# A fused decoder layer: the low parts of the expert weights' chunks are subtracted on GpSimd instead of VectorE

## The chip, the core and the metric

The kernel runs on one core of a Trainium2 chip. The metric is the time of one execution on the device, in microseconds (us). A core has five engines that run side by side, each through its own list of instructions in order, and wait for one another through semaphores: TensorE (PE: matrix products, with its weight loads on a row of their own, PEld), VectorE (DVE), ScalarE (ACT), GpSimd (POOL) and SyncE (SP, which here only issues transfers). Data lie in the on-chip memory SBUF, products land in PSUM, and transfers (DMA) move data between SBUF and the main memory HBM.

## The reference

The layer works on 1024 tokens of width 256 (16 batches of 64). It has three parts, each added to its input and layer-normalised: a linear attention with 16 heads of 128, a cross attention over a context, and a mixture of 8 experts of which each token takes two.

```
qkv = silu(x @ w_qkv);  q, k, v = split(qkv)          # 16 heads of 128
o = lightning_attention(q, k, v, slope)               # decayed, causal inside a batch
o = o * rsqrt(mean(o*o) + 1e-6) * rms_weight
x = layernorm(x + (sigmoid(x @ w_gate) * o) @ w_out)
x = layernorm(x + cross_attention(x, ctx) @ Wc.T + bc)
for e in range(8):                                    # experts
    h = silu(x @ w1[e].T) * (x @ w3[e].T)
    out += combine[:, e] * (h @ w2[e].T)
x = layernorm(x + out)
```

## The kernel before

All large products are made with operands split in two: a value is rounded to a shorter format (fp32r) for its high part, and what the rounding dropped, value minus high part, is its low part. A product is then low times high, high times low and high times high, three passes on TensorE.

The first stage, some 300 us long, is the linear attention. Its heads are taken in 8 pairs (`PAIRS`), and a pair in four steps: head 0 or 1 of the pair, first or second half of the tokens. So there are 32 steps; step `n` belongs to pair `it = n // 4` and is its step `s = n % 4`. Below, the steps of a pair are called first to fourth (`s` from 0 to 3). In each step TensorE projects q, k and the gate for step `n` (line 1223) and does the scores (line 1249) and the attention product (line 1260) for step `n - 1`. In the first two steps of a pair it also projects the values (line 1235, two parts into one PSUM bank, each copied out by ScalarE before the next may start) and multiplies the gated output of the pair before with the output weights (line 1275). So these two steps are about twice as long as the other two.

VectorE works one step behind: in step `n` it masks the scores (`pT`, line 859), takes the low part of the gated output (`go_l`, line 875), gates the attention output (`go`, line 866), adds the output products to a sum (line 883, first and second steps), and splits the coming weights: `w_h` and `w_l` (lines 821 and 823) in the first and third step, `wv_h` and `wv_l` (829, 831) in the fourth, where also the output weights are scaled (`wo_h`, `wo_l`, lines 922 and 927). ScalarE copies q, k, v out of PSUM, squares the attention output (`o_sq`, line 525) and makes the gated output's high part. GpSimd adds the squares (line 705), one instruction of 128x512 for a step, in a loop over the pairs.

Beside this, the stage splits the weights of all 8 experts for the last stage. They are cut in 30 chunks of 128x1162 (`CHUNKS`, `CHUNK`). A chunk goes through one chain, in two sets of buffers that take turns: SyncE loads it (`wf_raw`, line 346), ScalarE rounds it (`wf_h`, line 538, the last thing in its step), VectorE subtracts (`wf_l`, line 913), and SyncE stores both parts to HBM (lines 351 and 357). `SKEW = 2`: in step `n` ScalarE rounds chunk `n - 2`, and VectorE subtracts chunk `n - 3` as one of the last things of its step. SyncE issues everything in one written order. In step `n` it waits for the subtraction of chunk `n - 3`, stores its low part, and issues at once the load of chunk `n - 1` into the buffer that this frees; behind that come the step's other loads and fills and the store of the high part. ScalarE needs chunk `n - 1` at the end of step `n + 1`, and what it does next, the copies of q and v of step `n + 2`, stands behind that in its list.

The second stage is the cross attention, whose buffers take the place of the chunks' buffers, and the third the experts, whose weights are loaded from the stored parts. The diff touches the end of the first stage and the wait ahead of the second, nothing behind.

## Time and profile before

| what | value |
|---|---|
| time of a run, median of 3 | 568.88 us (568.77 to 570.24) |
| the profiled execution: its own time, and its span | 570.67 us, 568.9 us |
| PE busy, share of the span | 513.4 us, 90% |
| DVE busy | 316.7 us, 56% |
| ACT busy | 224.9 us, 40% |
| POOL busy | 111.2 us, 20% |
| mean granted TensorE clock | 0.959 of full speed |
| chain of waits that ended last, by engine | PE 70%, DVE 11%, issue 6%, DMA 6%, ACT 3% |

The profile is one execution taken by the hardware profiler. A busy share is a mean over three stages with different limits, so what a change is worth is read in the stage that it touches, from the waits there. The chain that ended last follows the end of the program back to what released each instruction; the share of an engine in it is time that this engine's work (or the transfer) stood on the path. An engine that is idle part of the time can still be late at the one place where another waits.

### The profile page before, as it was taken

How to read it: one execution, taken by the hardware profiler on the slowest of the kernel's cores; microseconds unless marked ns; L12 is line 12 of the kernel's file. 1: busy time of each engine (PE TensorE's matmuls, PEld its weight loads, DVE VectorE, ACT ScalarE, POOL GpSimd, SP SyncE). 2: the span in 40 equal slices, each digit the busy share in tenths (PEclk: the TensorE clock that was granted, in tenths of full speed). 3: DMA queues.
4: the chain of work that ended last, by engine and by line, in shares of the span. 5: the costliest groups of instructions: out<-in, count | busy, mean ns of one | idle time of the engine just before them, and what ended most of it. 6: DMA issues, size and time to landing. Idle time of an engine off the chain costs nothing.

```text
span 568.9 us, 11646 instructions
## 1 busy us (share of the span) xinstructions
PE 513.4 (90%) x4024; PEld 461.3 (81%) x4025; DVE 316.7 (56%) x622; ACT 224.9 (40%) x405; POOL 111.2 (20%) x159
## 2 busy tenths in 40 slices
PE   7999995999999999999979888997799999999920
PEld 7889895888888897888968666786799999999920
DVE  5374771674855748557474588746243344434346
ACT  4454542463454644546452365520222332222200
POOL 2010210210202112021022344663000000000264
PEclk9999997999999999999998999998799999999975
DMA  6537699795989997989883888111017588882133
GB/s 217 182 106 211 205 327 326 215 324 173 263 259 357 361 372 239 399 288 331 300 305 146 311 315 314 63 48 65 20 38 274 180 320 316 330 334 76 51 97 121
DMA packets 61051, 130.55 MB, mean 229 GB/s; under 512 B 11488, under 2 KB 35680, under 8 KB 61024
## 3 DMA queue, kind: packets, MB, share of 16 engines
q1 hardware_dynamic: 53440, 120.62, 61.2%
q10 hardware_dynamic: 6048, 5.38, 2.9%
q0 software_dynamic: 1536, 4.20, 2.3%
q8 instruction: 16, 0.26, 0.2%
q14 instruction: 11, 0.09, 0.0%
HBM read 72.92 MB, written 53.00 MB: 221 GB/s over the span
## 4 chain that ended last, share of the span: by engine, by line
PE 70%; DVE 11%; issue 6%; DMA 6%; ACT 3%; SPq 2%; POOL 2%; DVEq 0%; POOLq 0%; ACTq 0%
PE ps_qkgv L1223 16%; PE ps_qkgv L1470 14%; PE ps_y L1275 8%; PE ps_y L1495 8%; PE ps_qkgv L1235 7%; DMA wf_raw<-in_wf 4%; PE ps_o L1260 4%; DVE wf_l L913 2%; PE ps_s L1249 2%; PE ps_y L1360 2%; PE ps_s L1509 1%; PE ps_y L1207 1%; POOL v_all L768 1%; PE ps_y L1392 1%; SPq L351 1%
## 5 line engine op out<-in xcount | busy, mean ns | idle before, releaser
L705 POOL TENSOR_TENSOR sq_acc<-sq_acc,o_sq 128x512 f32<-128x512 f32 x30 | 44.8, 1492 | 229.5 <-ACT o_sq L525 220.1
L1223 PE MATMUL ps_qkgv<-xh,w_l 128*128 128x512 f32 x192 | 65.7, 423 | 0.0
L1223 PE MATMUL ps_qkgv<-xh,w_h 128*128 128x512 f32 x192 | 59.6, 391 | 1.1 <-ACT w_h L487 1.1
L1223 PE MATMUL ps_qkgv<-xl,w_h 128*128 128x512 f32 x192 | 59.9, 393 | 0.0
L913 DVE TENSOR_TENSOR wf_l<-wf_raw,wf_h 128x1162 fp32r<-128x1162 f32 x30 | 55.1, 1836 | 0.0
L866 DVE SCALAR_TENSOR_TENSOR go<-tg,ps_o 128x512 f32<-128x512 f32 x32 | 22.0, 688 | 56.6 <-issue 34.4
L538 ACT ACTIVATE wf_h<-wf_raw 128x1162 fp32r<-128x1162 f32 x30 | 35.3, 1176 | 34.3 <-DMA wf_raw<-in_wf 34.0
L883 DVE TENSOR_TENSOR acc<-acc,ps_y 128x512 f32<-128x512 f32 x32 | 21.9, 687 | 43.4 <-PE ps_y L1275 43.4
L1223 PEld LDWEIGHTS ps_qkgv<-xh,w_h 128*128 128x128 f32 x192 | 36.0, 188 | 9.6 <-ACT w_h L487 1.3
L1470 PE MATMUL ps_qkgv<-w_l,xt_h 128*128 x160 | 41.3, 340 | 2.2 <-DVE xt_l L1162 2.2
L1158 DVE TENSOR_TENSOR hid<-act_h,ps_qkgv 128x352 f32<-128x352 f32 x40 | 20.9, 522 | 40.0 <-ACT act_h L643 40.0
L1223 PEld LDWEIGHTS ps_qkgv<-xl,w_h 128*128 128x128 f32 x192 | 36.0, 188 | 8.1
L1470 PE MATMUL ps_qkgv<-w_h,xt_h 128*128 x160 | 39.5, 329 | 0.0
L1470 PE MATMUL ps_qkgv<-w_h,xt_l 128*128 x160 | 39.5, 329 | 0.0
L1260 PEld LDWEIGHTS ps_o<-pT,v 128*128 128x128 f32 x256 | 33.0, 197 | 5.5 <-DVE pT L859 4.6
L1260 PE MATMUL ps_o<-pT,v 128*128 128x128 f32 x256 | 35.2, 282 | 2.0 <-DVE pT L859 2.0
L643 ACT ACTIVATE act_h<-ps_qkgv 128x352 f32<-128x352 f32 x40 | 18.6, 465 | 45.7 <-PE ps_qkgv L1470 45.7
L1223 PEld LDWEIGHTS ps_qkgv<-xh,w_l 128*128 128x128 f32 x192 | 30.3, 189 | 3.6 <-DVE w_l L836 0.2
L859 DVE TENSOR_TENSOR pT<-ps_s,decay 128x512 f32<-128x512 f32 x32 | 21.9, 685 | 20.3 <-PE ps_s L1249 20.0
L658 ACT ACTIVATE hidT_h<-ps_s 128x512 fp32r<-128x512 f32 x20 | 12.0, 598 | 53.3 <-PE ps_o L1509 53.3
L1235 PE MATMUL ps_qkgv<-wv_l,xh 128*128 128x256 f32 x128 | 26.6, 290 | 7.0 <-ACT v L498 6.8
L525 ACT ACTIVATE o_sq<-ps_o 128x512 f32<-128x512 f32 x31 | 18.6, 599 | 33.5 <-DVE go L866 33.5
(221 smaller groups left out, 1125.6 us busy)
## 6 DMA issues: line engine op xcount, KB each, us to landing
wf_raw<-in_wf SPq DMA_DIRECT2D x30, 581.0 KB, 6.0
wf_hi<-wf_h SPq DMA_DIRECT2D x30, 581.0 KB, 7.1
wf_lo<-wf_l SPq DMA_DIRECT2D x30, 581.0 KB, 3.4
w_h<-wf_hi SPq DMA_DIRECT2D x32, 544.0 KB, 5.8
w_l<-wf_lo SPq DMA_DIRECT2D x32, 544.0 KB, 9.3
x_sorted<-zero SPq DMA_DIRECT2D x8, 1024.0 KB, 7.8
w_raw<-in_wa SPq DMA_DIRECT2D x16, 384.0 KB, 6.5
y_sorted<-zero SPq DMA_DIRECT2D x3, 1024.0 KB, 9.2
```

Source lines behind the costliest of these rows:

```text
L538: nc.scalar.activation(wf_h[par][:, :], wf_raw[par][:, :], ACT.Copy).then_inc(s_wfh, 1)
L705: nc.gpsimd.tensor_tensor(half, half, o_sq[s % 2][:, :], ALU.add).then_inc(s_sqa, 1)
L859: nc.vector.tensor_tensor(pT[s % 2][:, :].rearrange("p (j i) -> p j i", j=TH), ps_s[:, :].rearrange("p (j i) -> p j i", j=TH), head.to_bro ...
L866: nc.vector.scalar_tensor_tensor(out=go[s % 2][:, :], in0=tg[s % 2][:, :], scalar=1.0, in1=ps_o[:, :], op0=ALU.add, op1=ALU.mult).then_inc ...
L883: nc.vector.tensor_tensor(part, part, ps_y[b][:, :], ALU.add).then_inc(s_ya[b], 1)
L913: nc.vector.tensor_tensor(wf_l[par][:, :], wf_raw[par][:, :], wf_h[par][:, :], ALU.subtract).then_inc(s_wfl, 1)
L1223: ins = mm(bank[:, :], w[:, k, which, :], x[:, k, toks], start=(i == 0), stop=(i == len(passes) - 1))
L1235: ins = mm(ps_v[:, 2 * j * D:2 * (j + 1) * D], x[:, k, t0:t0 + P], w[:, k, :], start=(i == 0), stop=(i == len(passes) - 1))
L1260: ins = mm(ps_o[:, t], v_sb[c][:, j, a, :], pT[s % 2][:, t], start=True, stop=True)
L1275: ins = mm(ps_y[b][:, t * HID:(t + 1) * HID], g[:, t0:t0 + P], w[:, a, :], start=(n == 0), stop=(n == len(passes) - 1))
L1470: ins = mm(sc_all[:, 2 * c + g, 0:HB], x[par][:, k, :], w[:, bass.ds(at, 1), col:col + HB].rearrange("p a n -> p (a n)"), start=(n == 0), ...
L1495: ins = mm(ps_x[:, 0:HID], x[nxt][:, k, :], w[:, bass.ds(at1, 1), col:col + HID].rearrange("p a n -> p (a n)"), start=(n == 0), stop=(n == ...
```

## The change

VectorE's function `chunk_low` and its two calls are taken away. A function of the same name stands now in GpSimd's list, and is called for chunk `n - 2` right behind the sum of squares of step `n`, 30 times in all. GpSimd's loop over the pairs is written out for that. The squares of step `n` are made by ScalarE in step `n + 1`, so a chunk is subtracted in the same step as before, though at another place in it. VectorE's wait for the stores of the second set of buffers is moved ahead of the second stage, to where it waits for the first set's. What SyncE and ScalarE do is unchanged, and so are all semaphores and counts.

```
-            for s in range(4):
-                add_squares(s, s)
-            with pool.Fori(1, PAIRS) as it:
-                for s in range(4):
-                    add_squares(4 * it + s, s)
+            def chunk_low(c):
+
+                pool.wait_ge(s_wfh, c + 1)
+                if c >= 2:
+                    pool.wait_ge(s_stl[c % 2], 16 * (c // 2))
+                nc.gpsimd.tensor_tensor(wf_l[c % 2][:, :], wf_raw[c % 2][:, :], wf_h[c % 2][:, :],
+                                        ALU.subtract).then_inc(s_wfl, 1)
+
+            for n in range(STEPS):
+                add_squares(n, n % 4)
+                if n >= SKEW:
+                    chunk_low(n - SKEW)
...
-            def chunk_low(it, s):
-
-
-                c, back = 4 * it + s - SKEW - 1, (s - SKEW - 1) // 2
-                par = (s - SKEW - 1) % 2
-                dve.wait_ge(s_wfh, c + 1)
-                if not isinstance(c, int) or c >= 2:
-                    dve.wait_ge(s_stl[par], 16 * (2 * it + back))
-                nc.vector.tensor_tensor(wf_l[par][:, :], wf_raw[par][:, :], wf_h[par][:, :],
-                                        ALU.subtract).then_inc(s_wfl, 1)
-
...
-                    if not (first and s <= SKEW):
-                        chunk_low(it, s)
...
-            chunk_low(PAIRS, 0)
             add_out(PAIRS - 1, 0)
...
-            dve.wait_ge(s_sth[0], 16 * (CHUNKS // 2))
-            dve.wait_ge(s_stl[0], 16 * (CHUNKS // 2))
+            for b in range(2):
+                dve.wait_ge(s_sth[b], 16 * (CHUNKS // 2))
+                dve.wait_ge(s_stl[b], 16 * (CHUNKS // 2))
```

VectorE's list in the third and fourth step of a pair, before (the loop's body; what follows the tile's name is its shape, and the brackets hold the semaphores waited for):

```order
L866 SCALAR_TENSOR_TENSOR go<-tg,ps_o 128x512 [waits g_ready,o_done,y1_done]
L820 ISA [waits g_projected]
L821 CAST w_h<-w_raw 128x768 [waits w0_loaded]
L822 REGISTER_ALU
L823 TENSOR_TENSOR w_l<-w_raw,w_h 128x768 [waits hi_made]
L913 TENSOR_TENSOR wf_l<-wf_raw,wf_h 128x1162 [waits chunk_low_stored1,chunk_high_made]
L851 REGISTER_ALU
L859 ISA [waits o_done,scores_done]
L859 TENSOR_TENSOR pT<-ps_s,decay 128x512
L875 TENSOR_TENSOR go_l<-go,go_h 128x512 [waits go_high_made]
L866 SCALAR_TENSOR_TENSOR go<-tg,ps_o 128x512 [waits g_ready,o_done]
```

The same place with the change (lines behind the diff's first part are 7 higher):

```order
L873 SCALAR_TENSOR_TENSOR go<-tg,ps_o 128x512 [waits g_ready,o_done,y1_done]
L827 ISA [waits g_projected]
L828 CAST w_h<-w_raw 128x768 [waits w0_loaded]
L829 REGISTER_ALU
L830 TENSOR_TENSOR w_l<-w_raw,w_h 128x768 [waits hi_made]
L858 REGISTER_ALU
L866 ISA [waits o_done,scores_done]
L866 TENSOR_TENSOR pT<-ps_s,decay 128x512
L882 TENSOR_TENSOR go_l<-go,go_h 128x512 [waits go_high_made]
L873 SCALAR_TENSOR_TENSOR go<-tg,ps_o 128x512 [waits g_ready,o_done]
```

The subtraction of the chunk no longer stands between the split of the weights and the next step's mask.

GpSimd's list before, one turn of its loop, which is a pair:

```order
L704 REGISTER_ALU [waits o_squared]
L705 TENSOR_TENSOR sq_acc<-sq_acc,o_sq 128x512 [waits squares_added]
L700 REGISTER_ALU
L705 TENSOR_TENSOR sq_acc<-sq_acc,o_sq 128x512 [waits squares_added,o_squared]
L700 REGISTER_ALU
L705 TENSOR_TENSOR sq_acc<-sq_acc,o_sq 128x512 [waits squares_added,o_squared]
```

GpSimd's list with the change, two steps of a pair:

```order
L705 TENSOR_TENSOR sq_acc<-sq_acc,o_sq 128x512 [waits squares_added,o_squared]
L712 TENSOR_TENSOR wf_l<-wf_raw,wf_h 128x1162 [waits chunk_low_stored0,chunk_high_made]
L705 TENSOR_TENSOR sq_acc<-sq_acc,o_sq 128x512 [waits squares_added,o_squared]
L712 TENSOR_TENSOR wf_l<-wf_raw,wf_h 128x1162 [waits chunk_low_stored1,chunk_high_made]
```

Each sum of squares is now followed by a subtraction of 128x1162, which starts when the sum is through.

## Rows read from the trace of the kernel before

**Rows 1.** Costliest groups: line, engine, tiles, count | busy us, mean ns | idle before
```profile
L705 POOL TENSOR_TENSOR sq_acc<-sq_acc,o_sq 128x512 f32<-128x512 f32 x30 | 44.8, 1492 | 229.5 <-ACT o_sq L525 220.1
L913 DVE TENSOR_TENSOR wf_l<-wf_raw,wf_h 128x1162 fp32r<-128x1162 f32 x30 | 55.1, 1836 | 0.0
```

**Rows 2.** Who waited for whom: us in total, times, longest us
```profile
ACT wf_h L538 <- DMA wf_raw<-in_wf: 34.0, 17, 10.3
...
SPq L357 <- DVE wf_l L913: 152.2, 28, 11.8
```

**Rows 3.** The chain that ended last, in time: start us, us, what
```profile
67.59 2.46 DVE wf_l L913
70.44 5.06 DMA wf_raw<-in_wf
...
95.54 2.93 PE ps_qkgv L1235 x12
...
110.72 2.46 DVE wf_l L913
113.56 5.74 DMA wf_raw<-in_wf
...
254.53 1.32 DVE wf_l L913
```

**Rows 4.** Timeline, sixth pair's second and third step: start us, us, engine, idle before
```profile
209.60 1.30 POOL L705 TENSOR_TENSOR sq_acc<-sq_acc,o_sq 128x512 f32<-128x512 f32 x1 [10.35 <-ACT o_sq L525]
...
212.94 1.36 DVE L913 TENSOR_TENSOR wf_l<-wf_raw,wf_h 128x1162 fp32r<-128x1162 f32 x1
...
218.05 0.96 DVE L823 TENSOR_TENSOR w_l<-w_raw,w_h 128x768 fp32r<-128x768 f32 x1
...
218.26 1.89 POOL L705 TENSOR_TENSOR sq_acc<-sq_acc,o_sq 128x512 f32<-128x512 f32 x1 [7.35 <-ACT o_sq L525]
...
218.93 2.45 DVE L913 TENSOR_TENSOR wf_l<-wf_raw,wf_h 128x1162 fp32r<-128x1162 f32 x1
...
221.30 0.68 DVE L859 TENSOR_TENSOR pT<-ps_s,decay 128x512 f32<-128x512 f32 x1
...
221.77 0.43 SPq L346 DMA_DIRECT2D wf_raw<-in_wf  x1
...
222.03 0.97 PEld L1260 LDWEIGHTS ps_o<-pT,v 128*128 128x128 f32 x8 [0.76 <-DVE pT L859]
```

**Rows 5.** Timeline of ScalarE and TensorE at the start of the seventh pair
```profile
227.25 1.18 ACT L538 ACTIVATE wf_h<-wf_raw 128x1162 fp32r<-128x1162 f32 x1 [1.70 <-DMA wf_raw<-in_wf]
...
228.80 0.59 ACT L498 ACTIVATE v<-ps_qkgv 128x512 f32<-128x512 f32 x1
...
228.94 0.63 PE L1223 MATMUL ps_qkgv<-xh,w_h 128*128 128x512 f32 x2
229.45 0.50 PE L1235 MATMUL ps_qkgv<-wv_l,xh 128*128 128x256 f32 x2
```

**Rows 6.** Timeline of GpSimd near the program's start: its smallest two-input instruction
```profile
2.02 0.45 POOL L679 TENSOR_TENSOR dist<-dist,visible 128x128 f32<-128x128 f32 x1 [0.15 <-POOL visible L676]
```

**Rows 7.** Timeline at the end of the first stage: GpSimd, VectorE, TensorE
```profile
295.11 1.69 POOL L705 TENSOR_TENSOR sq_acc<-sq_acc,o_sq 128x512 f32<-128x512 f32 x1 [4.06 <-ACT o_sq L525]
...
298.53 0.67 DVE L875 TENSOR_TENSOR go_l<-go,go_h 128x512 fp32r<-128x512 f32 x1
...
299.26 0.50 PE L1275 MATMUL ps_y<-wo_h,go_l 128*128 128x256 f32 x2 [3.60 <-DVE go_l L875]
...
306.71 1.34 DVE L875 TENSOR_TENSOR go_l<-go,go_h 128x512 fp32r<-128x512 f32 x1 [1.18 <-ACT go_h L506]
...
310.07 0.47 PE L1275 MATMUL ps_y<-wo_h,go_l 128*128 128x256 f32 x2 [0.57 <-DVE acc L883]
```

**Rows 8.** Two stretches: us, busy us of PE, PEld, DVE, ACT, POOL; clock, DMA, GB/s
```profile
124.00:160.00 36.00, 34.56 (x259) 29.73 (x258) 22.98 (x30) 17.03 (x27) 6.00 (x4) 1.00 0.80 243
...
299.00:315.00 16.00, 15.01 (x87) 14.24 (x88) 5.77 (x9) 3.25 (x4) 3.68 (x5) 0.79 0.30 122
```

## The prediction, made before the result was known

> **What bounds the kernel now.** I read the page first, then the waits, then the chain of waits, and last the timeline of one pair of heads, since the page's shares are means over three stages and the change touches only the first. On the page the subtraction costs VectorE 55.1 us, 30 times 1836 ns, while GpSimd has 229.5 us of idle time ahead of its 30 sums [rows 1]. By shares alone the move looks free. The waits speak otherwise: ScalarE waits 34.0 us for loads of chunks, 17 times, and SyncE waits 152.2 us for the subtractions [rows 2]. SyncE loads a chunk only after the subtraction that it waits for, so the end of that instruction sets when a later chunk lands. In the chain of waits the reader sees this loop on the path: subtraction at 67.59, load at 70.44, and TensorE goes on at 95.54; again at 110.72 and 113.56; and the subtraction for the last time in this position at 254.53 [rows 3]. It is each time the third step of a pair, in pairs two to seven: six times.
>
> The timeline of the sixth pair shows the loop closing [rows 4, 5]. The subtraction of the third step runs from 218.93 to 221.38. SyncE issues the load at 221.77. It lands 5.5 us later, and ScalarE, which has waited 1.70 us for it, rounds the chunk from 227.25 to 228.43. Only then come its copies, among them that of v, from 228.80 to 229.39. TensorE may start the second part of the values when that copy is done, and does at 229.45. Two groups of matmuls follow one another there at about 0.47 us (the group at 228.94 would be followed at 229.41), so TensorE lost 0.04 us. The loop from subtraction to values has no slack left: whatever makes the third step's subtraction end later than now by d delays TensorE by d - (0.00 to 0.04), once in each pair.
>
> **When the subtraction ends now, and when it will.** Two engines are seen to get in each other's way in these rows. Alone, the sum of squares takes 1.30 us (at 209.60) and the subtraction 1.36 us (at 212.94). In the third step the sum, released at 218.26, takes 1.89, and the subtraction 2.45 [rows 4]. The split w_l ran until 219.01. If the sum began its work then, it needs 1.30 from there and ends at 220.31 or a little before (measured 220.15); if the subtraction began its work then, 1.36 later is 221.5 (measured 221.38). So they run one after the other, each whole: an instruction of either engine that reads two operands from SBUF shuts the other out. The same is seen at 306.71, where the low part go_l takes 1.34 us in place of 0.67 beside a sum [rows 7].
>
> With the change the sum keeps its place and ends at 220.15; the subtraction follows it on GpSimd. No row has 128x1162 on GpSimd. Its two-input instruction takes 0.45 us for 128 columns and 1.30 for 512 [rows 4, 6], which is 2.21 ns for a column, and 1.30 + 650 x 2.21 ns = 2.74 us for 1162. In proportion to the longer row it would be 1.30 x 1162 / 512 = 2.95. The least any row allows is the 1.36 of VectorE. I take 2.74, the line through both GpSimd rows. fp32r output costs VectorE nothing extra (go_l 0.67 beside 0.68 for pT), and I assume the same of GpSimd.
>
> So the third step's subtraction ends at 220.15 + 2.74 = 222.89, not 221.38: d = 1.51, of which TensorE feels 1.47. In the first and second step it is the other way about: there the sum ends at 210.90 and the subtraction would end at 213.64, not 214.30 [rows 4]; but the chain shows no load behind these steps on the path [rows 3], so 0.66 us earlier earns nothing. In the fourth step the subtraction is also later, by about the same 1.5 us; its load is used at the end of the long first step, which is then itself 1.5 us later. Cost: nothing, and if that cover were gone, 1.5 us a pair more.
>
> The Trainium skill, GPSIMD Engine Reference, section "3.1 Elementwise — side-by-side cycle accounting", puts a two-input GpSimd instruction at about 2.6 cycles for an element at 1.2 GHz. By that 1162 columns are 2.52 us, an estimate from that page, d would be 1.29 and the sum below 7.9 us in place of 9.2. The trace's own rows, 1.30 us for 512, lie a little above the page's 1.11, so the rows decide.
>
> **What VectorE wins.** It loses 55.1 us of work. In the third step pT stood behind the subtraction and began at 221.30; TensorE's weight load waited 0.76 us for it [rows 4]. pT reads PSUM and one SBUF operand, so I take it as free of the conflict, and this wait goes. It is worth nothing as long as TensorE later stands at the values anyway, waiting for the load: a stretch that begins earlier only waits longer. go_l, next in VectorE's list, reads two SBUF operands and will be shut out until 222.89, so the gate behind it comes at about 223.5, not 223.2. The scaling of the output weights in the fourth step is shut out in the same way for 2.74 us. Both end before the values' copy at 230.9 releases TensorE, and are covered by it.
>
> **The six turns.** 6 x 1.47 = 8.8 us. In pair two, where the zero fills of the next stage's buffers are issued behind the load, TensorE idles until 95.54 [rows 3]; the load's issue time starts that burst, so it moves by the same 1.5 us.
>
> **The end of the stage.** Here GpSimd sits twice ahead of TensorE [rows 7]. First, go_l at 298.53, for which TensorE waits 3.60 us. The sum of 295.11 will finish at about 296.8, the subtraction behind it would run until 299.5, and go_l from there until 300.2, not 299.2: +1.0. Second, the last sum ends at 307.5 with go_l waiting, and the last subtraction behind it. If the waiting go_l goes first, as the waiting sum did at 219, VectorE then has no subtraction ahead of its additions and TensorE's 0.57 us of wait at 310.07 is gone: -0.6. If GpSimd goes on, go_l ends 2.74 later and TensorE starts some 1.3 us later. I take the first. The last store of a low part, moved from about 309.4 to 310.9, then lands near 314.3, ahead of VectorE's first instruction of the next stage; the wait that was moved costs nothing, and at most 0.5 us. Together +0.4.
>
> **Sum.** 8.8 + 0.4 = 9.2 us. On the profiled execution (570.67 us, span 568.9) that gives 579.9 and a span of 578.1; the median of the runs shown is 568.88, 1.8 below that execution's own time and equal to its span, so the predicted time is 568.88 + 9.2 = 578.1 us.
>
> **Rivals.**
> *The two engines don't shut each other out (12%).* Then the sum ends at 218.26 + 1.30 = 219.56, the subtraction at 222.30, d = 0.92, TensorE feels 0.88, and 6 x 0.88 + 0.4 - 1.0 (go_l not shut out either) = 4.7 us: 573.6. Against it stand 1.89 and 2.45 beside 1.30 and 1.36. The Trainium skill, SBUF — State Buffer, section "Who interferes with whom", says that a VectorE instruction with two SBUF inputs and a GpSimd instruction that reads SBUF share a read interface which one holds for its whole instruction. By that rule the trace agrees, in the third step's 1.89 and 2.45 us, and this rival is out.
> *It costs more than the loop (12%).* If GpSimd's subtraction with fp32r output runs at half the rate of the sum, 5.5 us, d is 4.2 and the six turns 25 us: 594. A lesser form: 2.95 us and GpSimd going first at the end give 6 x 1.68 + 1.0 + 1.3 = 12.4 us, 581.3. In the same direction works the clock: TensorE will stand about 1.5 us longer in each turn. In 124 to 160 it idled 1.44 us in all and was granted 1.00; around 299 it had stood 3.60 us and was granted 0.79 for 16 us, some 3.4 us lost [rows 8]. One such fall gives 584.5.
> *Faster, 565.5 (5%).* The relieved VectorE decides: TensorE's wait for pT, up to 0.76 us, goes in six pairs without coming back at the values, and 0.6 at the end, 3 us or so together. It needs the subtraction to end by 221.38, so at most 1.23 us behind the sum's end, or a landing in 4.0 us in place of 5.5. For it: GpSimd has the idle time. Against it: a sum of less than half the columns takes 1.30.
> *Hidden (4%), 568.9.* ScalarE's wait of 1.70 us would have to hold slack; the values' start 0.06 us after the copy says it does not.
>
> **How the numbers follow.** The forecast has 67%. A measurement of this kernel can tell some 0.3%, 1.7 us, from no change. Slower by more: forecast, no shutting out and dearer, 91%; within: hidden, 4%; faster: 5%. The range goes from the end without shutting out, 573.6, to the fall of the clock, 584.5, rounded to 573.5 and 584.5; it leaves out the half rate (5 of its rival's 12%), the faster and the hidden case (9%), and some 4% for sizes of the forecast itself that miss by more than these bounds, 18% in all.
>
> **What would show it.** Right: GpSimd's group of 128x1162 at 2.7 to 3.0 us; in the third steps SyncE's load about 1.5 us later behind the gate than now, ScalarE's wait for loads grown from 34 by about 9 us or more, TensorE waiting for ScalarE's v about 1.5 us in each pair; the pairs, now 35.6 us apart (218.93 to 254.53 [rows 3, 4]), about 37.1; pT no longer waited for. Wrong: pairs no longer than 35.6 us, or the subtraction's load landing before ScalarE has finished the gate's copy of the fourth step, or a GpSimd instruction far from 2.74 us.

## The result, and the profile after

The changed kernel took 578.45 us (median of 4 runs, 577.54 to 581.81), the kernel before on the same chip 568.83 us (median of 4, 568.45 to 570.24): 1.0175 of the time, 95% interval 1.0131 to 1.022. The profiled execution after the change took 578.68 us with a span of 576.9 us, against 570.67 and 568.9. The two traces so differ by 8.0 us, the medians by 9.6, since the profiled execution of before was 1.8 us above its median.

The costliest groups of the changed kernel, as in [rows 1], show the work moved (line engine op tiles xcount | busy us, mean ns | idle before):

```profile
L705 POOL TENSOR_TENSOR sq_acc<-sq_acc,o_sq 128x512 f32<-128x512 f32 x30 | 43.9, 1464 | 161.1 <-ACT o_sq L525 152.6
L712 POOL TENSOR_TENSOR wf_l<-wf_raw,wf_h 128x1162 fp32r<-128x1162 f32 x30 | 82.3, 2744 | 0.0
```

VectorE's group of L913, 55.1 us, is gone, and GpSimd has 82.3 us more: 30 times 2.744 us, where the forecast had 2.74. The idle column of L712 is 0.0: each of the 30 subtractions starts as the sum ahead of it ends (223.15 behind a sum from 221.29 that took 1.89 us, below). Its chunk was ready by then; what GpSimd waits for is the squares of the sum.

The waits of the changed kernel, which answer to [rows 2] (us in total, times, longest us):

```profile
ACT wf_h L538 <- DMA wf_raw<-in_wf: 35.7, 18, 7.2
...
PE ps_qkgv L1229 <- ACT v L498: 13.9, 7, 2.8
...
SPq L357 <- POOL wf_l L712: 165.9, 28, 11.4
```

TensorE now waits for ScalarE's copy of v seven times, 13.9 us in all. Before, it was twice:

```profile
PE ps_qkgv L1235 <- ACT v L498: 6.8, 2, 5.7
```

SyncE waits for the subtraction as before, now on GpSimd. ScalarE's wait for loads hardly grew, 34.0 to 35.7, since its longest wait became shorter, in the turn of the zero fills (below).

The timeline of the changed kernel at the sixth pair's third step, up to the first values of the seventh pair, answers to [rows 4, 5] (start us, us, engine, line, operation, idle before):

```profile
219.90 0.69 DVE L873 SCALAR_TENSOR_TENSOR go<-tg,ps_o 128x512 f32<-128x512 f32 x1 [1.23 <-issue]
...
221.29 1.89 POOL L705 TENSOR_TENSOR sq_acc<-sq_acc,o_sq 128x512 f32<-128x512 f32 x1 [4.74 <-ACT o_sq L525]
...
223.15 2.68 POOL L712 TENSOR_TENSOR wf_l<-wf_raw,wf_h 128x1162 fp32r<-128x1162 f32 x1
223.32 0.69 DVE L866 TENSOR_TENSOR pT<-ps_s,decay 128x512 f32<-128x512 f32 x1 [1.27 <-PE ps_s L1243]
223.93 2.45 DVE L882 TENSOR_TENSOR go_l<-go,go_h 128x512 fp32r<-128x512 f32 x1
...
226.22 0.43 SPq L346 DMA_DIRECT2D wf_raw<-in_wf  x1
...
227.96 4.12 DVE L918 TENSOR_SCALAR wo_h<-wo_raw,rms_w 128x256 fp32r<-128x256 f32 x2
...
231.60 1.17 ACT L538 ACTIVATE wf_h<-wf_raw 128x1162 fp32r<-128x1162 f32 x1 [2.98 <-DMA wf_raw<-in_wf]
...
233.16 0.59 ACT L498 ACTIVATE v<-ps_qkgv 128x512 f32<-128x512 f32 x1
...
233.80 0.62 PE L1229 MATMUL ps_qkgv<-wv_l,xh 128*128 128x256 f32 x2 [1.80 <-ACT v L498]
```

Count from the gate `go` at 219.90. The subtraction ends at 225.83, 5.93 later; before, with its gate at 216.86, it was 221.38 - 216.86 = 4.52. The load is issued at 226.22, the rounding of its chunk (`wf_h`) starts 5.38 later (5.48 before), and the copy of v and the values follow at once. From gate to values it is 13.90 us, and was 12.59. pT begins at 223.32 without a subtraction ahead of it, and no matmul waits for it any more. go_l and the two scalings wo_h are shut out while GpSimd runs (2.45 us in place of 0.67, 4.12 us for two of about 0.34), and all of that ends before the values' copy.

The chain of waits of the changed kernel is no longer of the use that [rows 3] were: in this stage it walks back along GpSimd's own list, with "issue" where GpSimd waits for the squares, and does not reach TensorE. The loop is better measured by the times between the gates of the third steps. Their starts, read from the timelines, give for pairs two to eight (the last column is the end: from the last third step's gate to the stage's last gate):

| kernel | to pair 2 | 3 (fills) | 4 | 5 | 6 | 7 | 8 | end |
|---|---|---|---|---|---|---|---|---|
| before | 34.91 | 43.12 | 35.89 | 36.85 | 35.47 | 35.60 | 35.48 | 16.90 |
| after | 34.90 | 41.10 | 38.68 | 37.92 | 36.73 | 38.44 | 36.73 | 18.46 |
| difference | 0.0 | -2.02 | +2.79 | +1.07 | +1.26 | +2.84 | +1.25 | +1.56 |

(The column "3" is the time from the second pair's gate to the third's, which holds the long wait at 95.) Three turns grew by 1.07 to 1.26, two by 2.8, and one became shorter. To the last gate that is 8.7 us; 0.7 of it comes back behind.

The two long turns are those, outside the fills' turn, in which TensorE's granted clock fell behind the wait. Three stretches of the changed kernel behind a wait for v (window, its us, busy us of PE, PEld, DVE, ACT and POOL, granted clock, DMA share, GB/s):

```profile
121.00:126.00 5.00, 5.00 (x26) 4.78 (x25) 1.86 (x3) 1.13 (x3) 0.00 (x0) 0.66 1.07 313
233.00:239.00 6.00, 5.20 (x26) 4.99 (x27) 3.19 (x5) 2.07 (x5) 0.00 (x0) 0.72 1.03 414
160.00:165.00 5.00, 4.84 (x35) 4.58 (x36) 1.58 (x2) 2.61 (x6) 0.74 (x1) 1.00 1.06 332
```

At 120.69 and 233.80 TensorE had stood 2.01 and 1.80 us, and then ran at the lower level, 1.2 GHz (0.63 us for a group of values in place of 0.40). From these values to the next gate it is 24.56 and 24.54 us, where it was 23.01 in both turns before: a fall cost 1.5 us. At 160.16 it had stood 2.81 us, longer, and went on at 2.4 GHz.

In the fills' turn the order of the two kernels is reversed. The changed kernel's timeline there:

```profile
71.80 0.43 SPq L346 DMA_DIRECT2D wf_raw<-in_wf  x1
...
77.42 6.44 SPq L351 DMA_DIRECT2D wf_hi<-wf_h  x1
...
85.66 0.46 SPq L346 DMA_DIRECT2D wf_raw<-in_wf  x1
...
92.96 1.17 ACT L538 ACTIVATE wf_h<-wf_raw 128x1162 fp32r<-128x1162 f32 x1 [7.24 <-DMA wf_raw<-in_wf]
...
95.15 0.50 PE L1229 MATMUL ps_qkgv<-wv_l,xh 128*128 128x256 f32 x2 [2.29 <-ACT v L498]
```

SyncE's store of a high part took 6.44 us to issue behind the zero fills, and the load that ScalarE needs came out behind it, 13.86 us behind the third step's load, with which this burst begins. Before, it came 14.87 us behind it (from 70.44 [rows 3]):

```profile
85.31 0.79 SPq L346 DMA_DIRECT2D wf_raw<-in_wf  x1
```

TensorE started the values at 95.15, where it had been 95.54 [rows 3]. So the third step's load went out later behind the gate, as forecast, but the burst behind it was over sooner than in the trace of before; the first experiment below comes back to this. TensorE also arrived later (at 79.41 it had already stood 1.84 us for v, and its clock had fallen behind that), so that it stood 2.29 us instead of 5.70, and its clock did not fall a second time. The stretch 94 to 100, first before, then after:

```profile
94.00:100.00 6.00, 4.46 (x22) 4.42 (x23) 0.07 (x1) 2.57 (x5) 0.00 (x0) 0.56 1.00 349
```
```profile
94.00:100.00 6.00, 4.85 (x35) 4.59 (x36) 0.69 (x1) 3.63 (x8) 0.76 (x1) 1.00 1.05 379
```

A clock of 0.56 against 1.00: of the 2.02 us that this turn gained, 0.33 came ahead of the values (29.68 us from the gate in place of 30.01) and 1.69 behind them (11.42 us to the next gate in place of 13.11).

The end of the first stage of the changed kernel, as in [rows 7]:

```profile
303.57 2.88 POOL L712 TENSOR_TENSOR wf_l<-wf_raw,wf_h 128x1162 fp32r<-128x1162 f32 x1
304.42 2.59 DVE L882 TENSOR_TENSOR go_l<-go,go_h 128x512 fp32r<-128x512 f32 x1
...
307.06 0.79 PE L1269 MATMUL ps_y<-wo_h,go_l 128*128 128x256 f32 x2 [4.27 <-DVE go_l L882]
...
315.40 1.34 DVE L882 TENSOR_TENSOR go_l<-go,go_h 128x512 fp32r<-128x512 f32 x1 [1.18 <-ACT go_h L506]
...
316.14 3.12 POOL L712 TENSOR_TENSOR wf_l<-wf_raw,wf_h 128x1162 fp32r<-128x1162 f32 x1
...
318.05 0.48 PE L1269 MATMUL ps_y<-wo_h,go_l 128*128 128x256 f32 x2
```

The first go_l waits behind the subtraction and holds TensorE 4.27 us (3.60 before), after which the clock falls as it did in [rows 8]. At the last sum the waiting go_l goes ahead of GpSimd's next subtraction (1.34 against 3.12 us), and the 0.57 us wait for VectorE's addition is gone.

### The profile page after: what moved, and what is told of

Same layout as the page of the kernel before. It is cut to its first block, busy times and chain, and to the rows that moved or that the text cites. A ratio compares the mean times of both kernels' runs of the same rounds, so it can differ in the third digit from the quotient of the medians.

```text
span 576.9 us, 11604 instructions
## 1 busy us (share of the span) xinstructions
PE 513.6 (89%) x4024; PEld 462.8 (80%) x4025; DVE 302.6 (52%) x592; ACT 225.2 (39%) x405; POOL 191.4 (33%) x189
## 3 DMA queue, kind: packets, MB, share of 16 engines
q10 hardware_dynamic: 6048, 5.38, 2.8%
## 4 chain that ended last, share of the span: by engine, by line
issue 36%; PE 36%; POOL 17%; DVE 6%; ACT 2%; DMA 1%; DVEq 0%; POOLq 0%; ACTq 0%
PE ps_qkgv L1464 14%; POOL wf_l L712 14%; PE ps_y L1489 8%; PE ps_y L1354 2%; PE ps_s L1503 1%; PE ps_y L1201 1%; PE ps_qkgv L1217 1%; POOL v_all L775 1%; PE ps_y L1386 1%; POOL sq_acc L705 1%; PE ps_qkgv L1229 1%; PE ps_qkgv L1370 1%; PE ps_y L1331 1%; DVE pmax L998 1%; DVE prob L1005 1%
## 5 line engine op out<-in xcount | busy, mean ns | idle before, releaser
L712 POOL TENSOR_TENSOR wf_l<-wf_raw,wf_h 128x1162 fp32r<-128x1162 f32 x30 | 82.3, 2744 | 0.0
L538 ACT ACTIVATE wf_h<-wf_raw 128x1162 fp32r<-128x1162 f32 x30 | 35.3, 1176 | 35.8 <-DMA wf_raw<-in_wf 35.7
L1217 PEld LDWEIGHTS ps_qkgv<-xh,w_h 128*128 128x128 f32 x192 | 36.0, 188 | 10.3 <-ACT w_h L487 2.2
L1229 PE MATMUL ps_qkgv<-wv_l,xh 128*128 128x256 f32 x128 | 27.1, 294 | 13.9 <-ACT v L498 13.9
L1229 PEld LDWEIGHTS ps_qkgv<-wv_l,xh 128*128 128x128 f32 x128 | 21.3, 193 | 19.7 <-ACT v L498 17.0
L882 DVE TENSOR_TENSOR go_l<-go,go_h 128x512 fp32r<-128x512 f32 x32 | 36.4, 1137 | 1.2 <-ACT go_h L506 1.2
L1254 PEld LDWEIGHTS ps_o<-pT,v 128*128 128x128 f32 x256 | 34.9, 204 | 1.4
```

The costliest lines, as they stand in the source:

```text
L538: nc.scalar.activation(wf_h[par][:, :], wf_raw[par][:, :], ACT.Copy).then_inc(s_wfh, 1)
L712: nc.gpsimd.tensor_tensor(wf_l[c % 2][:, :], wf_raw[c % 2][:, :], wf_h[c % 2][:, :], ALU.subtract).then_inc(s_wfl, 1)
L882: nc.vector.tensor_tensor(go_l[a][:, toks], go[s % 2][:, :], go_h[a][:, toks], ALU.subtract).then_inc(s_gl, 1)
L1217: ins = mm(bank[:, :], w[:, k, which, :], x[:, k, toks], start=(i == 0), stop=(i == len(passes) - 1))
L1229: ins = mm(ps_v[:, 2 * j * D:2 * (j + 1) * D], x[:, k, t0:t0 + P], w[:, k, :], start=(i == 0), stop=(i == len(passes) - 1))
L1254: ins = mm(ps_o[:, t], v_sb[c][:, j, a, :], pT[s % 2][:, t], start=True, stop=True)
```

## The experiments

All ratios are to the kernel before on the same chip.

**The third step's subtraction alone back on VectorE** (7 of 30; GpSimd keeps 23).

```
-                if n >= SKEW:
+                if n >= SKEW and (n - SKEW) % 4 != 3:
...
+                    if s == 2 and not first:
+                        third_low(it)
```

> The changed kernel, but the subtraction in the third step of pairs two to eight (7 of the 30 chunks) is back on VectorE, at its old place behind the weights' split; the other 23 stay on GpSimd. Theory of the loop (the third step's late subtraction, its load, ScalarE's copies, TensorE's values): those seven end again some 3.8 us behind the gate, so nearly all of the loss goes, 567 to 571 us. Rival, the shared port (VectorE shut out by GpSimd's 2.74 us wherever it happens): 23 of 30 remain, so 568.8 + 9.6 x 23/30 = 576 us. Rival, the last two subtractions at the stage's end alone: no change, 578.

Measured: 569.92 us (10 runs) against 569.17 (28 runs), 1.0002 [0.9977, 1.0026]. Pairs 34.90, 40.87, 36.34, 36.85, 35.62, 35.61, 35.47, end 17.47. The groups and the sixth pair of this kernel:

```profile
L714 POOL TENSOR_TENSOR wf_l<-wf_raw,wf_h 128x1162 fp32r<-128x1162 f32 x23 | 63.6, 2766 | 0.0
L919 DVE TENSOR_TENSOR wf_l<-wf_raw,wf_h 128x1162 fp32r<-128x1162 f32 x7 | 16.1, 2295 | 0.0
```
```profile
217.40 2.45 DVE L919 TENSOR_TENSOR wf_l<-wf_raw,wf_h 128x1162 fp32r<-128x1162 f32 x1
...
225.73 1.18 ACT L538 ACTIVATE wf_h<-wf_raw 128x1162 fp32r<-128x1162 f32 x1 [1.70 <-DMA wf_raw<-in_wf]
```

ScalarE's wait is 1.70 us again, as in [rows 5]. So the loss sits in the third steps. In sum the other 23 subtractions cost nothing on GpSimd, and the 39 us of subtractions that VectorE is rid of (55.1 less the 16.1 of L919) earn nothing.

One turn stands out: the fills' turn is 40.87 here, 2.25 shorter than before, though the third step's subtraction ends where it did before, 4.52 us behind the gate. Its lines:

```profile
70.57 0.43 SPq L346 DMA_DIRECT2D wf_raw<-in_wf  x1
...
84.48 0.45 SPq L346 DMA_DIRECT2D wf_raw<-in_wf  x1
...
93.56 0.71 PE L1241 MATMUL ps_qkgv<-wv_l,xh 128*128 128x256 f32 x2 [3.49 <-ACT v L498]
```

From load to load it is 13.91 us, 13.83 in the next experiment and 13.86 in the changed kernel, against 14.87 in the trace of before, where the second load then took 8.04 us to its rounding, against 6.88 here. Measured against this run, the changed kernel starts these values 1.77 us later behind the gate (29.68 against 27.91) and wins 1.54 back behind them (11.42 against 12.96), where the clock held after 2.29 us of standing and fell after 3.49. So the shorter turn is not a gain of the change's third step. Why the burst took longer before stays open: there is one trace of that kernel, and the other 23 subtractions also stand elsewhere in it.

**The same chain, a shorter instruction**: GpSimd subtracts 512 of the 1162 columns; the others' low parts stay zero.

```
-                nc.gpsimd.tensor_tensor(wf_l[c % 2][:, :], wf_raw[c % 2][:, :], wf_h[c % 2][:, :],
+                nc.gpsimd.tensor_tensor(wf_l[c % 2][:, 0:512], wf_raw[c % 2][:, 0:512], wf_h[c % 2][:, 0:512],
```

> The changed kernel with GpSimd subtracting only 512 of a chunk's 1162 columns (the rest of the low part is left out and stays at zero). It takes about 1.30 us and not 2.74, so the third step's subtraction ends at about 1.30 + 1.30 us behind the sum's start of work, 0.1 us later than on VectorE before. Theory of the loop: d is 0.1 us, the loss goes, 566 to 571 us. Rival (the order of the work or the move itself costs, not the length): half of the loss or more stays, 573 to 578 us.

Measured: 568.0 us against 569.17, 0.9972 [0.994, 1.0003]; pairs 34.90, 41.69, 35.99, 36.48, 35.79, 35.87, 35.62, end 17.28.

```profile
L715 POOL TENSOR_TENSOR wf_l<-wf_raw,wf_h 128x512 fp32r<-128x512 f32 x30 | 40.0, 1333 | 0.0
```

1.41 us less on GpSimd, and the turns from pair 4 to pair 8 come back to within 0.4 us of before's. With the engine, the place in its list and the semaphores as in the change, the length of this instruction is what decides at that place.

**The fills taken out of the turn**, in the kernel before and in the changed one: the zero fills are issued in the third step of the stage instead of the seventh (which is the second pair's third).

```
-                if n == 6:
+                if n == 2:
```

> The kernel before with the two zero fills (k_all, v_all, 3.1 MB) issued in step 2 in place of step 6, where the DMA engines are little used (share 0.28). If the stall of 5.7 us around 95 us and the slow clock behind it come from these fills, the pair of 43.1 us becomes one of about 35.6: 561 to 563 us. If the chunk loop alone makes that stall: 568.8.

> The changed kernel with the same fills issued in step 2. In the trace of the changed kernel the turn in which the fills lie costs 2.1 us less than before, and not 1.5 more as forecast. Theory (the fills pin the end of that stall, so the later subtraction is hidden in it): without the fills this turn costs what the others cost, so the difference between this kernel and the kernel before with early fills is 9.6 + 2.1 + 1.5 = 13 us or so (11.5 to 14.5), 573 to 576 us. Rival (that turn is an accident of the clock or of one run): the difference stays 9.6 us, 571 to 572 us.

Measured: before with early fills 565.57 us, 0.9923 [0.9892, 0.9954], pairs 34.90, 35.84, 36.11, 36.27, 35.44, 35.48, 35.67; changed with early fills 575.87 us, 1.0097 [1.0066, 1.0127], pairs 34.90, 37.50, 37.16, 41.04, 36.80, 38.46, 38.40. The fills' turn goes from 43.1 to 35.8, so the fills made it long. With them gone this turn costs +1.66 with the change, where it had gained 2.02, and TensorE waits in it as in any other. The same place in the two kernels, before with early fills first:

```profile
78.87 0.50 PE L1235 MATMUL ps_qkgv<-wv_l,xh 128*128 128x256 f32 x2
```
```profile
80.25 0.50 PE L1229 MATMUL ps_qkgv<-wv_l,xh 128*128 128x256 f32 x2 [2.37 <-ACT v L498]
```

That the later subtraction costs this turn nothing in sum only while the fills lie in it is shown by these turns. By medians the two kernels differ by 10.3 us, against 9.6 with the fills in place: short of the 11.5 to 14.5 expected, and nearer to the rival's 9.6. The clock fell in other turns here (one grew by 4.77), so the medians alone don't size it. Of the 7.6 us that before with early fills wins up to the stage's last gate, its span shows 5.0; where the rest went was not followed.

**The clock.** Five products of 128x512 whose result is not used run ahead of the values' second part, in the time in which TensorE stands.

```
+                if s == 0 and not first:
+                    keep_busy(5, ps_y[0][:, :], wa_h[a][:, 0, 0, :], xh[:, 0, 0:HALF])
```

> The changed kernel with five products of 128x512 more, into a bank whose sums VectorE has taken, ahead of the second part of the values in the first step of pairs two to eight: TensorE works there for about 1.2 us where it stood 1.6 to 2.8 us waiting for ScalarE's copy. In the profile of the changed kernel the granted clock fell in three of six such turns, and those turns cost some 1.5 us more than the others. Theory (the fall follows from standing there, and is a part of the loss): the falls go and the time comes down by up to 3 x 1.5 us, 574 to 576 us. Rival (the falls have another cause, or cost nothing on the path): 578 us or, with the products in the way, up to 580.

Measured: 578.29 us, 1.0126 [1.0098, 1.0154], against 574 to 576 expected. The clock held in most turns, but it fell behind a wait of 1.77 us at 162.71, where the products ran too. As this came from another chip than the changed kernel's time, both were run again on one chip.

> The changed kernel itself, a second time, beside its variant with five further products. All theories: 1.010 to 1.020 of before. What is asked is where TensorE's clock falls. In the changed kernel's first trace the gates of the third step stood 41.1, 38.7, 37.9, 36.7, 38.4 and 36.7 us apart from pair two to pair seven, and the values ran at 0.63 us a group (the 1.2 GHz level) behind the waits of pairs one, three and six. If the fall belongs to the place (each time the same wait), the same three turns are long again, by 1.5 us or more over the others. If it belongs to the single execution, other turns are long, and the turns without a fall keep to 36.6 to 37.9.

> The changed kernel with five products of 128x512 ahead of the second part of the values in each first step from pair two on, a second time, now on the same chip as the changed kernel alone. If the falls of the clock are 3 to 4 us of what the change costs, and the products lie wholly inside the wait for v, this kernel is 1 to 4 us (0.2 to 0.7%) faster than the changed one. If the products cost in the turns without a long wait (seven turns, up to 1.1 us each, as the first trace of this variant had it in pair one) what they save in the others, the two are within 0.3% of each other. If the clock has no part in the loss, it is slower than the changed kernel by 2 us or more.

Measured: changed 580.08 us, 1.0165 [1.0121, 1.0209]; with the products 579.45 us, 1.0159 [1.0132, 1.0187]. No difference in the total. The turns show why:

| kernel | to pair 2 | 3 (fills) | 4 | 5 | 6 | 7 | 8 | end |
|---|---|---|---|---|---|---|---|---|
| changed, again | 34.90 | 40.88 | 39.14 | 37.69 | 36.69 | 38.50 | 36.95 | 18.27 |
| with products | 36.04 | 43.58 | 37.14 | 37.82 | 36.98 | 36.91 | 36.88 | 18.56 |

The same place in the two kernels, the changed one first:

```profile
121.38 0.53 PE L1229 MATMUL ps_qkgv<-wv_l,xh 128*128 128x256 f32 x2 [2.47 <-ACT v L498]
121.72 0.61 PE L1229 MATMUL ps_qkgv<-wv_h,xl 128*128 128x256 f32 x2
```
```profile
122.15 1.30 PE L1201 MATMUL ps_y<-xh,w_h 128*128 128x512 f32 x5
124.32 0.50 PE L1229 MATMUL ps_qkgv<-wv_l,xh 128*128 128x256 f32 x2 [0.88 <-ACT v L498]
124.66 0.40 PE L1229 MATMUL ps_qkgv<-wv_h,xl 128*128 128x256 f32 x2
```

In the second run of the changed kernel the same two turns are long as in the first, 39.14 and 38.50. With products they are 37.14 and 36.91, shorter by 2.00 and 1.59, and the turns in which the clock had held change by -0.07 to +0.29. Of the 2.00, 0.46 lies ahead of the values, which started 14.12 us behind the gate in place of 14.58; from the values to the next gate the two turns are shorter by 1.54 and 1.52. So a fall of the clock costs 1.5 us a turn, as in the first trace, and two of them are some 3 us of the change's loss. The products' own price falls elsewhere: 1.14 in the turn to the second pair, where TensorE had not waited for v at all, and 2.70 in the fills' turn, where TensorE stood 3.53 us and then fell:

```profile
96.12 0.79 PE L1229 MATMUL ps_qkgv<-wv_l,xh 128*128 128x256 f32 x2 [3.53 <-ACT v L498]
```

Why the clock holds behind the wait of 2.58 at 160.62 and falls behind the one of 1.86 at 234.28 in the same trace stays open: the length of the wait alone does not decide it.

**The same move, placed earlier**: GpSimd subtracts ahead of the step's sum, not behind it.

```
             for n in range(STEPS):
-                add_squares(n, n % 4)
                 if n >= SKEW:
                     chunk_low(n - SKEW)
+                add_squares(n, n % 4)
```

> The changed kernel with GpSimd's subtraction of chunk n - 2 ahead of the sum of squares of step n, and not behind it: it starts when ScalarE has rounded the chunk, nearly a step earlier, so the load behind it is issued several us earlier. GpSimd shuts VectorE out as long as before. Theory of the loop: TensorE's waits for v go, pairs of 35 to 36 us, 564 to 571 us. Rival, the shared port as a cost of its own: go_l, the weights' splits and the scaling still wait 30 times for up to 2.7 us, 575 us or more.

Measured: 564.9 us against 571.4, 0.9901 [0.9867, 0.9935]; pairs 35.58 to 35.61 throughout, the fills' turn among them, end 19.30. The sixth pair's third step of this kernel:

```profile
212.45 2.72 POOL L712 TENSOR_TENSOR wf_l<-wf_raw,wf_h 128x1162 fp32r<-128x1162 f32 x1 [0.17 <-ACT wf_h L538]
...
213.02 2.70 DVE L882 TENSOR_TENSOR go_l<-go,go_h 128x512 fp32r<-128x512 f32 x1
...
215.56 0.43 SPq L346 DMA_DIRECT2D wf_raw<-in_wf  x1
...
227.03 1.18 ACT L538 ACTIVATE wf_h<-wf_raw 128x1162 fp32r<-128x1162 f32 x1
```

The subtraction follows the rounding of its own chunk directly (0.17 us), the load goes out at 215.56 and is needed 11.5 us later. (The chunk that was late before, rounded in the fourth step, is loaded here at 206.81 and rounded at 217.84.) ScalarE has no wait there, and TensorE none for v in the whole trace. The subtraction still takes 2.72 us and still shuts go_l out for 2.70. So GpSimd's pace and the shutting out do not make the kernel slow by themselves; they do at the place behind the sum, where the next load waits for the end of the subtraction.

**And on VectorE, placed earlier**: the kernel before with early fills, and the third step's subtraction ahead of the split of the weights.

```
-                if n == 6:
+                if n == 2:
...
                     if s == 2:
+                        if not first:
+                            chunk_low(it, s)
                         if not last:
...
-                    if not (first and s <= SKEW):
+                    if not (first and s <= SKEW) and s != 2:
                         chunk_low(it, s)
```

> Neither kernel's order: the kernel before (all subtractions on VectorE), with the zero fills in step 2 and the third step's subtraction ahead of the weights' split in VectorE's list, not behind it. It then runs before GpSimd's sum starts and ends about 2.5 us earlier. Theory of the loop: the load lands 2.5 us earlier, the last waits for v go, and the pairs come down by 0.3 to 0.5 us from 35.5: 2 to 3 us below the kernel with early fills alone (565.6), 562 to 564 us. Rival (VectorE's list is as long as before, and the mask behind it waits as before): 565.6 us.

Measured: 561.38 us, 0.9841 [0.9793, 0.9889]; pairs 34.91, then 35.45 to 35.97, end 16.88. TensorE waits for v once, 0.2 us: the wait goes in the same way without GpSimd moving. Part of the gain is that of the early fills, 0.9923 by themselves; to the stage's last gate the early place wins 1.5 us over them (265.07 against 266.57 from the first third step's gate).

**Two repairs of the end.** With the subtraction first, the end takes 19.30 us. First the scaling of the output weights is moved to the second step in every pair:

```
-                    if s == 3:
+                    if s == 1:
                         scale_out(it)
```

> GpSimd's subtraction ahead of the step's sum, and the scaling of the output weights on VectorE at the end of the second step instead of the fourth. With the subtraction first alone the pairs stood 35.60 us apart, no load was late, and TensorE never stood for v; the third step's go_l still took 2.7 us beside the sum. If the two instructions of the scaling with two operands from SBUF still delay TensorE through that exclusion in the fourth step, the pairs come to 35.0 to 35.4 us and the time to 561 to 563, against 564.9 for the subtraction first alone. The rival: TensorE's own work (some 35.4 us a pair) is the bound already, and it stays within 1 us of 564.9.

Measured: 561.82 us, 0.9853 [0.9824, 0.9882]; pairs 35.78 to 35.82, end 13.99. The forecast of shorter pairs fell: they are 0.2 us longer. The gain came from the end, where the subtraction first alone has (first fence) and this kernel has (second):

```profile
290.38 3.10 DVE L882 TENSOR_TENSOR go_l<-go,go_h 128x512 fp32r<-128x512 f32 x1
293.53 0.80 PE L1269 MATMUL ps_y<-wo_h,go_l 128*128 128x256 f32 x2 [5.62 <-DVE go_l L882]
```
```profile
289.64 1.34 DVE L882 TENSOR_TENSOR go_l<-go,go_h 128x512 fp32r<-128x512 f32 x1
291.04 0.50 PE L1269 MATMUL ps_y<-wo_h,go_l 128*128 128x256 f32 x2 [2.19 <-DVE go_l L882]
```

TensorE stands 2.19 us instead of 5.62, and its clock does not fall. Then the scaling is moved in the last pair alone, and the kernel with the early subtraction on VectorE is run beside it:

```
-                    if s == 3:
+                    if s == (1 if last else 3):
                         scale_out(it)
```

> GpSimd's subtraction ahead of the step's sum, and the scaling of the output weights moved to the second step in the last pair alone. With it moved in every pair, the stage's end was 5.3 us shorter (13.99 us from the last third step's gate to the last gate, against 19.30), since the last but one low part go_l no longer stood behind the scaling and took 1.34 us in place of 3.10; but the pairs were 0.19 us longer (35.80 against 35.60). If the two effects belong to these two places, this kernel has both good halves: pairs of 35.60, an end of about 14.0, a span of 555 to 557. Rival: the 0.19 us a pair has another cause and stays, span 557 to 558.

> The kernel before with the zero fills in the third step and the third step's subtraction ahead of the weights' split, all on VectorE, a second time, beside the best version with GpSimd. All theories: 0.980 to 0.988 of before, a span of 558 to 561. If GpSimd is of use at all here, it is slower than the other kernel of this call by 2 us or more; if the order alone matters, the two are within 2 us.

Measured: 562.08 us, 0.9884 [0.9843, 0.9925], and 562.24 us, 0.9879 [0.9837, 0.992]. In the first the pairs are 35.60 as hoped and go_l takes 1.34 us, but the span is 559.5, above the 555 to 557 expected. The last turn, in which the scaling now stands earlier, is 36.30, which was not followed, and the end is 15.48: the clock fell there this time (0.84 from 292 to 300), though TensorE had stood 2.18 us, as long as in the kernel before, where it held. The two times are equal within what can be measured. So the best kernels found, at 0.984 to 0.988 of before, include one with the subtraction on GpSimd and one with it on VectorE. They differ in the fills and the scaling too, so that the engine makes no difference at an early place is likely but not shown.

## Why the prediction was right, and where its steps missed

The time was forecast at 578.1 us and came out at 578.45. That it came so near is in part luck: terms of the sum missed in opposite directions. So it is taken apart here by the traces (8.0 us between the spans, 9.6 between the medians, against 9.2 forecast):

| term | forecast | measured |
|---|---|---|
| fills' turn | +1.5 | -2.0 |
| three turns at full clock | +4.4 | +3.6 (1.07, 1.26, 1.25) |
| two turns in which the clock fell | +2.9 | +5.6 (2.79, 2.84) |
| stage's end | +0.4 | +0.9 (1.56, then 0.7 back) |

- **The bound: held.** Gate, sum, subtraction, load, rounding, copy, values is the loop. Undoing the third step's part alone gives before's time, shortening the instruction does, and issuing it earlier gives a shorter one.
- **The instruction: held**, 2.744 us against 2.74. The Trainium skill, GPSIMD Engine Reference, section "3.1 Elementwise — side-by-side cycle accounting", made it 2.52 by the estimate in the prediction; the measurement lies 0.22 above, as the trace's shorter rows did, and decides.
- **The shutting out: held.** The sum takes 1.89 beside w_l as before, go_l 2.45 beside the subtraction, while pT with its operand from PSUM takes 0.69. The rival without it (573.6) falls. That it does little harm off the path is shown by the subtraction placed first, where go_l takes 2.70 and the kernel is 1% faster than before.
- **The size of a turn: 1.47 forecast, 1.07 to 1.26 measured.** The subtraction ends 1.41 later behind the gate, not 1.51 (2.68 us in this place and not 2.74, and a start 0.04 earlier), and the load lands 0.10 sooner (5.38 against 5.48 us). That is 1.31 in the sixth pair. In the turns without a fall, those to the fifth, sixth and eighth pair, the way from the third step's gate to the values grew by 1.07, 1.16 and 1.16. Two things made it less: the load landed 0.35, 0.05 and 0.09 sooner, and behind the third steps of pairs five and seven there was slack after all (before, the values started 2.41 and 2.36 us behind the rounding's start, and 2.20 in the sixth pair). The step read "no slack" off the sixth pair and took it for all.
- **The fills' turn: wrong, in sign.** The step let this turn grow by the 1.5 us by which the load is late. Against the run with the third step on VectorE, the start of the values did move so, by 1.77 us. What the step left out is the stretch behind them: where TensorE arrives later and stands less, its clock holds, and 1.54 us come back. That leaves +0.2 against this run; the other -2.25 lie between this run and the trace of before, on which the step was built and in which the burst took longer (14.87 us against 13.91, and 8.04 against 6.88 behind it). Whether the other 23 subtractions did that, or only that execution, is open.
- **The clock: a rival that came true in part.** It stood as the upper end, for a fall at one place, by the price of the stage's end (3.4 us). It fell in two of the loop's turns, at 1.5 us each. The text's 584.5 for one fall does not follow from its sum: 578.1 and 3.4 make 581.5; only on top of the dearer form, 581.3, is it 584.7. Against the forecast the terms stand at -3.5 (fills' turn), -0.8 (three turns), +2.7 (two turns with a fall) and +0.5 (end), -1.1 together: the sum held because the first and the third nearly cancel by chance.
- **The end: too small by 0.5.** go_l ended at 307.0 after 2.59 us, with the order as forecast at both places; that TensorE's longer stand and low clock follow from it was not counted.
- **The signs to look for:** the pairs were forecast at 37.1 us apart and are 36.7 to 38.7; ScalarE's wait was to grow by 9 us or more and grew by 1.7, since its longest single wait fell from 10.3 to 7.2 in the fills' turn. This sign was badly chosen: a total that holds one large wait of another cause can't show six small ones.

## What to carry to other kernels

Before an instruction is moved to an idle engine, find what waits for its end and count from the last thing that it waits for: its new place in a list can cost more than the engine's spare time is worth. Here the same move was 1.7% slower behind the sum and 1.0% faster ahead of it. Where an engine stands long behind a burst of transfers, compare the whole turn, from gate to gate, and in more than one kernel: a later start can be made up behind the stand, and what stands behind the burst can move for another reason.

## What the runs showed of the hardware that was not expected

- A scaling or a cast of VectorE, with a single tensor from SBUF, is shut out too, while pT, with one operand from PSUM, was not (0.69 us). For the scaling the prediction had 2.74 us; the two scalings wo_h took 4.12 us beside GpSimd's sum and subtraction, against 0.34 each. And with the subtraction early on VectorE, the rounding w_h took 1.65 us in place of 0.55 beside a sum of GpSimd:

```profile
209.44 1.71 POOL L705 TENSOR_TENSOR sq_acc<-sq_acc,o_sq 128x512 f32<-128x512 f32 x1 [7.36 <-ACT o_sq L525]
209.92 1.65 DVE L821 CAST w_h<-w_raw 128x768 fp32r<-128x768 f32 x1
```

  The Trainium skill, SBUF — State Buffer, section "Who interferes with whom", names casts and scalings among the operations that can take the shared ports; these rows agree.
- Where two instructions wanted the shared ports, the one that was already waiting went first: go_l of 315.40 ahead of the subtraction that GpSimd had next in its list (1.34 against 3.12 us), and before, the sum of 218.26 ahead of VectorE's subtraction of 218.93.
- A wait of TensorE that is 1.5 us longer cost up to twice as much, since the granted clock fell behind it in two of the five turns outside the fills; in the second run of the same kernel it was the same two. The wait's length does not decide it: behind 2.81 us the clock held, behind 1.80 it fell.
